# A four-sequence tower kernel: two 128-by-1024 transposes taken from TensorE to VectorE and HBM, and the second linear layer moved

## The chip, the cores and the metric

The kernel runs on the 8 cores of one Trainium2 chip. Each core takes 4 of the 32 sequences of 512 tokens, with all the weights; the cores do not speak to each other. The metric is the device time of the slowest core, in microseconds (us).

The engines are TensorE (PE), VectorE (DVE), ScalarE (ACT) and GpSimd (POOL); SyncE (SP) and ACT issue the plain DMAs, POOL the gathers. SBUF is the memory on the chip, PSUM the banks that PE writes, HBM the memory outside.

## What is computed

```python
h = table[x] * keep[x]                                   # rows of 256
n = layernorm(h)
u, res = split(n @ in_proj_w.T)                          # 512 and 256
u = causal_conv4(u) + conv_b                             # per channel
gated = u * sigmoid(softplus(u @ dt_proj_w.T + dt_proj_b))
s[t] = 0.9 * s[t-1] + 0.1 * gated[t]
h = h + s @ out_proj_w.T + res
n = layernorm(h)
xd = blocks of 32 of n, rounded to the fp6 grid, times the block's scale
h = h + xd @ wd.T + bias                                 # wd: ffn weight, rounded likewise
```

## The kernel before

A sequence is 512 tokens (4 chunks of 128) by 256 features. The program is written out by hand, one instruction stream for each engine, with semaphores between them; the order of the calls at the end of each engine's block is the order in which it runs. The four sequences are interleaved in it: while PE projects one, DVE and ACT normalise and quantise another.

For each sequence s:

- ACT normalises the rows to n1 (`normalise1`), with tokens on the partitions. PE turns them by 8 transposes of 128x128 into the PSUM tile psU (`transpose_n1`), and ACT and DVE split psU into a high and a low part, nT_hi and nT_lo (`split_nT`), so that three fast matmuls stand for one in fp32.
- PE makes the four 128-channel tiles of u (`in_proj`), with sequence 2 and 3 all in the two banks of psU. ACT does the convolution's first tap, DVE the other three (`convolve`), ACT and POOL split u into u_hi and u_lo (`split_u`).
- PE makes z (`dt_proj`), ACT its tanh, DVE the product with u (`gate`), ACT and POOL g_hi and g_lo (`split_g`), and PE the output projection (`out_proj`). DVE does the recurrence (`scan`), and PE adds it and the residual part in psO (`merge`).
- DVE makes h2 and its statistics (`add_h`, `statistics2`, `variance2`), POOL the inverse root, ACT n2 (`normalise2`). DVE quantises: `block_max`, `block_scale`, `inverse_scale`, `round_to_grid`, `dequantise`, which gives xd.
- For sequence 0 and 1 PE turns xd into psU (`transpose_all_xd`), ACT and DVE split it (`split_xT`), and PE does 24 matmuls (`linear`), into psO for sequence 0 and psZ for sequence 1. POOL adds the bias to h2 (`add_bias`), DVE the linear result (`add_linear`), and SP stores (`store`).

The last sequence is done in halves of 256 tokens (`last_dt_proj`, `last_out_proj`, scans with a carry), to shorten what is left at the end. In PE's stream the second linear stands between the two halves' output projections, and the first half's merge is `first_half_merge`, which turns the scanned half with the transpose flag and then adds the residual in the same bank.

psU is a shared place: transposed rows, u's banks, and the last sequence's output projection all go through it, so what writes it waits for who reads it.

Of the kernel before, what the change touches and what calls it, by code (L numbers as in the profile page):

```python
# [24 lines left out]
F32 = mybir.dt.float32  # L25
# [7 lines left out]
P = 128  # L33
# [19 lines left out]
def lm_tower_kernel(nc, x, table, in_wT, small, dt_wT, out_wT, ffn_w, ffn_b, out):  # L53
# [7 lines left out]
    NB = D // BLOCK  # L61
    LAST = NSEQ - 1
# [5 lines left out]
    with ExitStack() as ctx:  # L68
# [9 lines left out]
        def sems(name, count):  # L78
# [33 lines left out]
        xT_2, xT_3 = sb("xT_2", [P, KD, T]), sb("xT_3", [P, KD, T])  # L112

# [21 lines left out]


# [31 lines left out]
                             "var1_ready", "rstd1_ready", "nmr1_ready"))  # L168
        n1_chunk, n1_ready, n1_turned, nT_hi_ready, nT_lo_ready = (
# [88 lines left out]
        def turned_before(s, turn):  # L258
            return NSEQ - 2 + nth_turn(s, turn) - 1
# [12 lines left out]
        def _(sp):  # L272
# [34 lines left out]
        def _(pool):  # L307
# [167 lines left out]
            add_bias(1)  # L475
            split_u(3, 0)
            split_u(3, 1)
            split_u(3, 2)
# [12 lines left out]
        def _(act):  # L491
# [61 lines left out]
            def split_nT(s):  # L553
                act.wait_ge(n1_turned, s)
# [42 lines left out]
            def normalise2(s, part=None):  # L597
# [3 lines left out]
                for c in range(C)[span(part)]:  # L601
                    ins = act.activation(n2[:, c, :], h2_of(s)[:, c, :], ACT.Identity, bias=nmr2[:, c:c + 1],
                                         scale=rstd2[:, c:c + 1])
                ins.then_inc(n2_ready, 1)

            def split_xT(s):
                act.wait_ge(xd_turned, s + 1)
                act.activation(xT_hi[:], psU[:], ACT.Copy).then_inc(xT_hi_ready, 1)
# [89 lines left out]
            split_u(2, 3)  # L698
            split_nT(3)
            split_xT(0)  # L700
# [4 lines left out]
            normalise2(1)  # L705
            split_g(2, 1)
            split_g(2, 2)
            tanh(2, 3)

            first_tap(3, 0)  # L710
            first_tap(3, 1)
            split_g(2, 3)
# [28 lines left out]
        def _(dve):  # L741
# [209 lines left out]
            def dequantise(s, part=None):  # L951
                bs = block_span(part)
                if s > 0:
                    dve.wait_ge(xd_turned, turned_before(s, 0) if s >= 2 else 1)
# [4 lines left out]

            def split_xT(s):  # L960
                dve.wait_ge(xT_hi_ready, s + 1)
                dve.tensor_tensor(xT_lo[:], psU[:], f32(xT_hi[:]), ALU.subtract).then_inc(xT_lo_ready, 1)
# [74 lines left out]
            variance2(1)  # L1037
            split_nT(3)
            split_xT(0)
            gate(2, 0)  # L1040
            gate(2, 1)
            gate(2, 2)
            block_max(1)
            gate(2, 3)
# [4 lines left out]
            convolve(3, 0, 0, 1, 0, 1, 1)  # L1049
            dequantise(1)  # L1050
            add_linear(0)
            scan(2, 0)
            scan(2, 1)
            convolve(3, 2, 2, 3, 2, 3, 3)
# [7 lines left out]
            for half in range(2):  # L1062
                last_gate(half, 0)
                last_gate(half, 1)
            scan(LAST, 0, 0)
            scan(LAST, 1, 0)
            block_max(2)
# [3 lines left out]
            add_linear(1)  # L1071
            add_h(LAST, 0)
            statistics2(LAST, 0)
            last_variance2(0)
            dequantise(2)

            scan(LAST, 0, 1)
            scan(LAST, 1, 1)
            block_max(LAST, 0)
# [22 lines left out]
        def _(pe):  # L1102
# [43 lines left out]
            def transpose_all_xd(s):  # L1146
                pe.wait_ge(xd_ready, s + 1)
                if s == 0:
                    pe.wait_ge(nT_lo_ready, 3)
                else:  # L1150
                    psU_convolved(LAST)
# [41 lines left out]
            def u_bank_free(s, m):  # L1193
# [8 lines left out]
                elif s == 3 and m == 0:  # L1202
                    pe.wait_ge(xT_lo_ready, 1)
# [155 lines left out]
            def first_half_merge():  # L1359

                chunks = range(C)[half_span(0)]
                for d in range(KD):
                    pe.wait_ge(scan_ready[d], nth(LAST, 0))
                    for c in chunks:
                        pe.matmul(psO[:, c, d * P:(d + 1) * P], scanned[:, d, c * P:(c + 1) * P], ident[:],
                                  start=(d == 0 and c == chunks[0]), stop=False, is_transpose=True)
                for c in chunks:
                    ins = residual(LAST, c, start=False, stop=(c == chunks[-1]))
                ins.then_inc(merged[0], 1)

# [106 lines left out]
            transpose_n1(3)  # L1477
            dt_proj(2, (2, 3), (0, 1))
            transpose_all_xd(0)
# [88 lines left out]
```

## Time and profile before

| | us |
|---|---|
| median of 3 runs | 152.54 (152.39 to 153.9) |
| the profiled execution | 154.07 |
| its span on the slowest core | 152.3 |
| spans of the 8 cores | 149.5 to 152.3 |
| PE busy | 135.8 |
| DVE busy | 117.6 |
| POOL busy | 87.5 |
| ACT busy | 83.6 |

The span runs from the first to the last instruction of the slowest core; the execution's time has 1.8 us more around it. Times in a timeline are counted from the start of the span. A matmul's row lasts longer than the distance to the next one, since matmuls overlap; the distance between starts is what one costs.

### The profile page before, as it was taken

To read this page: it belongs to the slowest core of one execution; us is meant where nothing else is said; L and a number is where in the kernel's file an instruction comes from. 1 tells how busy PE (TensorE), PEld (TensorE's weight loads), DVE (VectorE), ACT (ScalarE), POOL (GpSimd) and SP (SyncE) were. 2 spreads that over 40 slices of the span, in tenths; PEclk is the share of its full clock that TensorE was granted. 3 is DMA by queue.
4 is the path that set the end of the run, shared out by engine and by line. 5 is a ranking of instruction groups with operands and counts; after the bars stand their busy time and mean duration, and the time that the engine had idled before them with its cause. 6 is when DMAs were issued, how large, how long until landed. Compare 5 with 4: busy or idle time off the path is not lost.

```text
span 152.3 us, 2217 instructions; the slowest of 8 cores (149.5 to 152.3 us)
## 1 busy us (share of the span) xinstructions
PE 135.8 (89%) x788; PEld 117.4 (77%) x788; DVE 117.6 (77%) x204; ACT 83.6 (55%) x162; POOL 87.5 (57%) x102
## 2 busy tenths in 40 slices
PE   0094997999999999999999899999999989999990
PEld 0083986866878799788889688888999989999770
DVE  0154599999799998989999843899999255997950
ACT  3254469387899762499953259453432496005620
POOL 5752746957979975939993603649436075040260
PEclk9998699999999999999999999999999999999998
DMA  4867135701400013000000000000300000030016
GB/s 44 237 92 244 49 98 144 97 2 39 104 2 2 0 49 94 0 0 0 0 4 0 0 0 0 0 4 0 138 0 0 0 4 2 4 138 0 2 64 211
DMA packets 5035, 7.12 MB, mean 47 GB/s; under 512 B 800, under 2 KB 3744, under 8 KB 5024
## 3 DMA queue, kind: packets, MB, share of 16 engines
q1 hardware_dynamic: 4112, 4.86, 11.5%
q0 software_dynamic: 768, 2.11, 6.0%
q8 instruction: 6, 0.10, 0.2%
q14 instruction: 5, 0.04, 0.1%
q10 hardware_dynamic: 144, 0.01, 0.1%
HBM read 4.88 MB, written 2.10 MB: 46 GB/s over the span
## 4 chain that ended last, share of the span: by engine, by line
PE 57%; DVE 24%; DMA 5%; ACT 4%; issue 4%; POOL 3%; DVEq 0%; ACTq 0%
DVE u L854 10%; DMA rows<-table,ids 3%; PE psT L1308 2%; PE psT L1312 2%; PE psT L1309 2%; POOL rows L325 2%; PE psU L1213 2%; PE psZ L1243 2%; PE psO L1328 2%; PE psO L1424 2%; PE psO L1330 2%; PE psO L1329 2%; PE psT L1238 2%; PE psU L1220 2%; PE psT L1237 2%
## 5 line engine op out<-in xcount | busy, mean ns | idle before, releaser
L374 POOL TENSOR_TENSOR u_lo<-u,u_hi 128x512 fp32r<-128x512 f32 x16 | 21.7, 1367 | 11.1 <-ACT u_hi L571 11.0
L854 DVE SCALAR_TENSOR_TENSOR u<-psU,smalls,u 128x511 f32<-128x511 f32 (+2 forms) x36 | 25.8, 744 | 1.4 <-ACT u L564 0.8
L380 POOL TENSOR_TENSOR g_lo<-g,g_hi 128x512 fp32r<-128x512 f32 x12 | 15.9, 1334 | 13.0 <-ACT g_hi L582 12.9
L325 POOL DMA_INDIRECT rows<-table,ids x16 | 17.0, 1064 | 5.7 <-issue 4.0
L571 ACT ACTIVATE u_hi<-u 128x512 fp32r<-128x512 f32 x16 | 10.0, 630 | 11.4 <-DVE u L854 11.4
L564 ACT ACTIVATE u<-psU,smalls 128x512 f32<-128x512 f32 x12 | 9.2, 775 | 6.3 <-PE psU L1220 5.6
L1107 PE MATMUL psZ<-ident 128*128 128x128 f32 x20 | 4.2, 388 | 7.7 <-DMA rows<-table,ids 7.7
L1237 PE MATMUL psZ<-u_hi,dt_hi 128*128 128x512 f32 x24 | 9.7, 406 | 1.2 <-ACT u_hi L571 1.2
L1107 PEld LDWEIGHTS psZ<-ident 128*128 128x128 f32 x20 | 3.9, 299 | 7.7 <-issue 7.7
L518 ACT ACTIVATE rows<-rows 128x256 f32<-128x256 f32 x16 | 7.8, 503 | 3.6 <-DMA rows<-table,ids 3.6
L1237 PE MATMUL psT<-u_hi,dt_hi 128*128 128x512 f32 x24 | 9.7, 403 | 0.0
L1328 PE MATMUL psO<-in_hi,nT_hi 128*128 128x256 f32 x32 | 9.6, 300 | 0.0
L1308 PE MATMUL psT<-g_hi,ow_hi 128*128 128x512 f32 x24 | 9.6, 400 | 0.0
L1238 PE MATMUL psT<-u_hi,dt_lo 128*128 128x512 f32 x24 | 9.5, 397 | 0.0
L1309 PE MATMUL psT<-g_hi,ow_lo 128*128 128x512 f32 x24 | 9.5, 396 | 0.0
L1312 PE MATMUL psT<-g_lo,ow_hi 128*128 128x512 f32 x24 | 9.5, 396 | 0.0
L1238 PE MATMUL psZ<-u_hi,dt_lo 128*128 128x512 f32 x24 | 9.5, 396 | 0.0
L534 ACT ACTIVATE n<-rows,nmr,rstd 128x256 f32<-128x256 f32 x14 | 7.4, 590 | 3.6 <-POOL nmr L367 3.1
L1329 PE MATMUL psO<-in_lo,nT_hi 128*128 128x256 f32 x32 | 9.0, 282 | 0.0
L854 DVE SCALAR_TENSOR_TENSOR u<-psO,smalls,u 128x511 f32<-128x511 f32 (+2 forms) x12 | 8.7, 743 | 0.5 <-ACT u L564 0.2
L1330 PE MATMUL psO<-in_hi,nT_lo 128*128 128x256 f32 x32 | 9.0, 281 | 0.0
L404 POOL TENSOR_TENSOR rstd<-ve,neg_half 128x2 f32<-128x2 f32 x2 | 2.3, 1148 | 11.0 <-DVE ve L924 11.0
(207 smaller groups left out, 445.7 us busy)
## 6 DMA issues: line engine op xcount, KB each, us to landing
dt_stage<-dt_wT SPq DMA_DIRECT2D x4, 256.0 KB, 3.5
out<-h SPq DMA_DIRECT2D x2, 512.0 KB, 3.2
g<-in_wT SPq DMA_DIRECT2D x2, 384.0 KB, 5.2
ow_stage<-out_wT SPq DMA_DIRECT2D x1, 512.0 KB, 4.7
out<-h SPq DMA_DIRECT2D x2, 256.0 KB, 2.3
rows<-table,ids POOLq DMA_INDIRECT x16, 2.9
h<-ffn_w SPq DMA_DIRECT2D x1, 256.0 KB, 6.3
out<-dt_stage SPq DMA_DIRECT2D x1, 256.0 KB, 2.4
```

Of the source, the lines that this page charges most:

```text
L325: pool.indirect_dma_start(out=rows[:, s, c, :], out_offset=None, in_=table, in_offset=at).then_inc(done, 16)
L374: pool.tensor_tensor(u_lo[:, m, :], u[:, m, :], f32(u_hi[:, m, :]), ALU.subtract).then_inc(u_lo_ready[m], 1)
L380: pool.tensor_tensor(g_lo[:, m, :], g[:, m, :], f32(g_hi[:, m, :]), ALU.subtract).then_inc(g_lo_ready[m], 1)
L854: dve.scalar_tensor_tensor(u[:, m, back:T], u_psum_tile(s, m)[:, 0:T - back], conv_w[:, m, TAPS - 1 - back:TAPS - back], u[:, m, back:T], ...
L1237: pe.matmul(z_psum_tile(m), dt_hi[:, k, o], u_hi[:, k, :], start=(k == 0), stop=False)
L1238: pe.matmul(z_psum_tile(m), dt_lo[:, k, o], u_hi[:, k, :], start=False, stop=False)
L1308: pe.matmul(psT[:, d, :], ow_hi[:, k, o], g_hi[:, k, :], start=(k == 0), stop=False)
L1309: pe.matmul(psT[:, d, :], ow_lo[:, k, o], g_hi[:, k, :], start=False, stop=False)
L1312: ins = pe.matmul(psT[:, d, :], ow_hi[:, k, o], g_lo[:, k, :], start=False, stop=(k == M - 1))
L1328: pe.matmul(psO[:, c, :], nT_hi[:, s % 2, k, t], in_hi[:, k, RES], start=(start and k == 0), stop=False)
L1329: pe.matmul(psO[:, c, :], nT_hi[:, s % 2, k, t], in_lo[:, k, RES], start=False, stop=False)
L1330: ins = pe.matmul(psO[:, c, :], nT_lo[:, s % 2, k, t], in_hi[:, k, RES], start=False, stop=(stop and k == KD - 1))
```

## The change

Two of the sets of 8 transposes leave PE: those of n1 for the last sequence and those of xd for the first. In their place:

- ACT writes n1 of the last sequence, and n2 of the first, in blocks of 32 columns (views `n1_blocks`, `n2_blocks`), so that xd comes out in the same order.
- DVE turns each 32x32 block (`turn_n1`, `turn_blocks`: one instruction over 128x1024 each), from SBUF to SBUF, into xT_2's and linear_copy's memory.
- The turned rows are written to HBM by one DMA each: n by SP, x by ACT (`write_turned`). Four DMAs on SP read them back, each into 32 partitions, with the blocks now in their places (`load_blocks`); together this is the whole transpose.
- `split_nT(3)` and `split_xT(0)` read the loaded tiles in SBUF, no longer psU.

Then the order changes:

- On PE, `linear(0)` goes from ahead of `in_proj(3, 0)` to behind `out_proj(2)`. `linear(1)` goes from between the two halves' output projections to behind the second one and its residual. `first_half_merge` is gone; `last_residual(0)` and `last_merge(0)` do its work, the latter without the transpose flag. The transposes of xd(2) both come behind `last_merge(1)`, the bias rows behind them.
- On ACT, `split_xT(0)` comes behind `tanh(2, 3)` and `split_g(2, 2)`, and `normalise2(1)` behind the first two first taps of sequence 3.
- On POOL, `add_bias(1)` comes behind `split_u(3, 1)`.
- On DVE, `split_xT(0)` comes behind the gates of sequence 2, the four quantising steps of sequence 1 behind the first convolution of sequence 3, `add_linear(0)` behind the scans. In the tail, `add_h(LAST, 0)` comes straight behind the first half's scans, `add_linear(1)` behind `dequantise(2)`.

The first place is DVE's stream from the gates of sequence 2 to sequence 3's second convolution (g: gate; u<-psU: convolution; amax, bscale, brecip, q: the quantising of sequence 1; xd: its dequantise; scanned: scan; h<-h,psO: add_linear). Before:

```order
L863 SCALAR_TENSOR_TENSOR g<-psT,u 128x512
L929 TENSOR_REDUCE amax<-n 128x32
L863 SCALAR_TENSOR_TENSOR g<-psT,u 128x512
L935 TENSOR_SCALAR bscale<-amax 128x32
L941 RECIPROCAL brecip<-bscale 128x32
L948 SCALAR_TENSOR_TENSOR q<-n,brecip 128x1024
L854 SCALAR_TENSOR_TENSOR u<-psU,smalls,u 128x511
...
L956 SCALAR_TENSOR_TENSOR xd<-q,bscale 128x1024
L969 TENSOR_TENSOR h<-h,psO 128x1024
L883 SCALAR_TENSOR_TENSOR scanned<-decay,psT 128x512 x2
L854 SCALAR_TENSOR_TENSOR u<-psU,smalls,u 128x511
```

And now:

```order
L938 SCALAR_TENSOR_TENSOR g<-psT,u 128x512 x2
L1046 TENSOR_TENSOR xT_lo<-xT,xT_hi 128x1024
L929 SCALAR_TENSOR_TENSOR u<-psU,smalls,u 128x511
...
L1004 TENSOR_REDUCE amax<-n 128x32
L1010 TENSOR_SCALAR bscale<-amax 128x32
L1016 RECIPROCAL brecip<-bscale 128x32
L1023 SCALAR_TENSOR_TENSOR q<-n,brecip 128x1024
L958 SCALAR_TENSOR_TENSOR scanned<-decay,psT 128x512 x2
L1054 TENSOR_TENSOR h<-h,psO 128x1024
L1033 SCALAR_TENSOR_TENSOR xd<-q,bscale 128x1024
L929 SCALAR_TENSOR_TENSOR u<-psU,smalls,u 128x511
```

The xT_lo row, which reads xT now, follows the four gates; the rows from amax to q stand behind the convolution and ahead of the scans.

The second place is POOL's stream at the same time (g_lo, u_lo: the low parts of sequences 2 and 3; h<-h,bias: add_bias(1)). Before:

```order
L399 TENSOR_TENSOR nmr<-nm,rstd 128x4
L380 TENSOR_TENSOR g_lo<-g,g_hi 128x512 x4
L412 TENSOR_TENSOR h<-h,bias 128x1024
L374 TENSOR_TENSOR u_lo<-u,u_hi 128x512 x4
L393 TENSOR_TENSOR nm<-mv,minus 128x4
```

And now:

```order
L440 TENSOR_TENSOR nmr<-nm,rstd 128x4
L421 TENSOR_TENSOR g_lo<-g,g_hi 128x512 x4
L415 TENSOR_TENSOR u_lo<-u,u_hi 128x512 x2
L455 TENSOR_TENSOR h<-h,bias 128x1024
L415 TENSOR_TENSOR u_lo<-u,u_hi 128x512 x2
L434 TENSOR_TENSOR nm<-mv,minus 128x4
```

The bias row has moved behind two of the four u_lo.

The third place is DVE's stream in the last sequence, from the last gate's scan on (scanned<-decay,psU: first half; scanned<-decay,scanned,psU: second half; h<-h,psZ: add_linear(1); dt_stage<-rows,psO: add_h(LAST)). Before:

```order
L883 SCALAR_TENSOR_TENSOR scanned<-decay,psU 128x256 x2
L929 TENSOR_REDUCE amax<-n 128x32
L935 TENSOR_SCALAR bscale<-amax 128x32
L941 RECIPROCAL brecip<-bscale 128x32
L948 SCALAR_TENSOR_TENSOR q<-n,brecip 128x1024
L969 TENSOR_TENSOR h<-h,psZ 128x1024
L892 TENSOR_TENSOR dt_stage<-rows,psO 128x512
L906 BN_STATS stats<-dt_stage 128x6 x2
...
L956 SCALAR_TENSOR_TENSOR xd<-q,bscale 128x1024
L883 SCALAR_TENSOR_TENSOR scanned<-decay,scanned,psU 128x256 x2
```

And now:

```order
L958 SCALAR_TENSOR_TENSOR scanned<-decay,psU 128x256 x2
L967 TENSOR_TENSOR dt_stage<-rows,psO 128x512
L981 BN_STATS stats<-dt_stage 128x6 x2
...
L1004 TENSOR_REDUCE amax<-n 128x32
L1010 TENSOR_SCALAR bscale<-amax 128x32
L1016 RECIPROCAL brecip<-bscale 128x32
L1023 SCALAR_TENSOR_TENSOR q<-n,brecip 128x1024
L958 SCALAR_TENSOR_TENSOR scanned<-decay,scanned,psU 128x256 x2
L1033 SCALAR_TENSOR_TENSOR xd<-q,bscale 128x1024
L1054 TENSOR_TENSOR h<-h,psZ 128x1024
```

add_h of the first half follows the first scans directly, ahead of amax to q of sequence 2, and add_linear(1) has come behind the second scans.

The diff, cut to what the order rows do not show:

```diff
+        xT = sb("xT", [P, C * D])
+        turned_n = nc.dram_tensor("turned_n", (P, C * D), F32, kind="Internal").ap()
+        turned_x = nc.dram_tensor("turned_x", (P, C * D), F32, kind="Internal").ap()
...
+            def load_blocks(to, turned, loaded):
+                for q in range(QUARTERS):
+                    blocks = turned.rearrange("(a j) (q n) -> q j a n", a=QUARTERS, q=QUARTERS)[q]
+                    sp.dma_start(to[q * BLOCK:(q + 1) * BLOCK, :].rearrange("j (a n) -> j a n", a=QUARTERS),
+                                 blocks).then_inc(loaded, 16)
+            def reorder_n():
+                sp.wait_ge(n_turned, 1)
+                sp.dma_start(turned_n, n_blocks).then_inc(n_written, 16)
+                sp.wait_ge(n_written, 16)
+                load_blocks(nT, turned_n, nT_loaded)
+            def reorder_x():
+                sp.wait_ge(x_written, 16)
+                load_blocks(xT, turned_x, xT_loaded)
...
+            reorder_n()
+            reorder_x()
             sp.wait_ge(result_ready, 1)
             store(0)
...
             def last_inverse_root2(half):
...
+                if half == 0:
+                    pool.wait_ge(n2_ready, LAST)
...
             def split_nT(s):
+                if s == LAST:
+                    act.wait_ge(nT_loaded, QUARTERS * 16)
+                    act.wait_ge(merged[1], s - 1)
+                    act.activation(by_token(nT_hi[:, s % 2]), nT_by_token, ACT.Copy).then_inc(nT_hi_ready, 1)
+                    return
...
+            def write_turned():
+                act.wait_ge(x_turned, 1)
+                act.dma_start(turned_x, x_blocks).then_inc(x_written, 16)
...
+                act.wait_ge(xT_loaded, QUARTERS * 16)
+                act.activation(by_token(xT_hi[:]), xT_by_token, ACT.Copy).then_inc(xT_hi_ready, 1)
...
             split_u(2, 3)
+            write_turned()
             split_nT(3)
-            split_xT(0)
...
+            def turn_n1():
+                dve.wait_ge(n1_ready, NSEQ)
+                dve.transpose(n_blocks, flat(n1[:])).then_inc(n_turned, 1)
...
+            def turn_blocks():
+                dve.wait_ge(xd_ready, 1)
+                dve.transpose(x_blocks, flat(xd[:])).then_inc(x_turned, 1)
...
             dequantise(0)
+            turn_n1()
             convolve(2, 2, 2, 3, 2, 3, 3)
+            turn_blocks()
             add_h(1, 0)
...
-                elif s == 3 and m == 0:
-                    pe.wait_ge(xT_lo_ready, 1)
+                elif s == 3 and m < 2:
+                    pe.wait_ge(u_ready[m + 2], 3)
...
-            transpose_n1(3)
             dt_proj(2, (2, 3), (0, 1))
-            transpose_all_xd(0)
             for m in range(M):
                 dt_proj(2, (m,), (2, 3))
-            linear(0)
...
             out_proj(2)
+            linear(0)
...
             last_out_proj(0)
-            linear(1)
-            first_half_merge()
+            last_residual(0)
+            last_merge(0)
             last_out_proj(1)
             last_residual(1)
+            linear(1)
+            last_merge(1)
+            transpose_xd(2, 0)
+            transpose_xd(2, 1)
             pe.wait_ge(bias_split_ready, 1)
             bias_rows(2, 0)
             bias_rows(2, 1)
-            transpose_xd(2, 0)
-            last_merge(1)
-            transpose_xd(2, 1)
```

## Rows read from the trace of the kernel before

**Rows 1.** The page's line of engines: busy us, share of span, instructions.
```profile
PE 135.8 (89%) x788; PEld 117.4 (77%) x788; DVE 117.6 (77%) x204; ACT 83.6 (55%) x162; POOL 87.5 (57%) x102
```
**Rows 2.** Timeline of PE, 82 to 97 us: start, duration, line, operation, [idle<-releaser].
```profile
82.60 0.27 PE L1330 MATMUL psO<-in_hi,nT_lo 128*128 128x256 f32 x1
...
83.71 0.48 PE L1237 MATMUL psT<-u_hi,dt_hi 128*128 128x512 f32 x1
...
87.22 1.06 PE L1154 MATMUL psU<-ident,xd 128*128 128x128 f32 x8 [0.46 <-DVE nT_lo L843]
...
93.73 0.28 PE L1394 MATMUL psO<-ffn_hi,xT_hi 128*128 128x256 f32 x1
...
96.60 0.39 PE L1213 MATMUL psU<-nT_hi,in_hi 128*128 128x512 f32 x1
```
**Rows 3.** Timeline of PE, 110 to 115 us.
```profile
110.66 0.60 PE L1349 MATMUL psO<-ident,scanned 128*128 128x128 f32 x4
...
114.40 1.03 PE L1154 MATMUL psU<-ident,xd 128*128 128x128 f32 x8
```
**Rows 4.** Timeline of DVE, 97 to 114 us.
```profile
97.40 0.96 DVE L935 TENSOR_SCALAR bscale<-amax 128x32 f32<-128x32 f32 x1
...
99.94 4.28 DVE L854 SCALAR_TENSOR_TENSOR u<-psU,smalls,u 128x511 f32<-128x511 f32 x6
104.14 1.77 DVE L956 SCALAR_TENSOR_TENSOR xd<-q,bscale 128x1024 f32<-128x1024 fp8e4 x1
...
109.21 4.25 DVE L854 SCALAR_TENSOR_TENSOR u<-psU,smalls,u 128x511 f32<-128x511 f32 x6
113.38 0.68 DVE L892 TENSOR_TENSOR h<-rows,psO 128x512 f32<-128x512 f32 x1
```
**Rows 5.** Timeline of DVE, 127 to 139 us.
```profile
127.50 1.26 DVE L883 TENSOR_TENSOR_SCAN scanned<-decay,psU 128x256 f32<-128x256 f32 x2 [2.04 <-PE psU L1295]
128.68 1.20 DVE L929 TENSOR_REDUCE amax<-n 128x32 f32<-128x1024 f32 x1
...
131.66 1.21 DVE L969 TENSOR_TENSOR h<-h,psZ 128x1024 f32<-128x1024 f32 x1
...
134.72 1.22 DVE L956 SCALAR_TENSOR_TENSOR xd<-q,bscale 128x1024 f32<-128x1024 fp8e4 x1
...
137.93 0.69 DVE L929 TENSOR_REDUCE amax<-n 128x16 f32<-128x512 f32 x1 [0.70 <-ACT n L602]
138.67 0.69 DVE L892 TENSOR_TENSOR dt_stage<-rows,psO 128x512 f32<-128x512 f32 x1
```
**Rows 6.** Timeline of DVE at 78.5 us.
```profile
78.52 4.27 DVE L854 SCALAR_TENSOR_TENSOR u<-psU,smalls,u 128x511 f32<-128x511 f32 x6
```
**Rows 7.** The page's DMA issues (count, KB, us to landing), then SP's line 281.
```profile
dt_stage<-dt_wT SPq DMA_DIRECT2D x4, 256.0 KB, 3.5
out<-h SPq DMA_DIRECT2D x2, 512.0 KB, 3.2
...
out<-dt_stage SPq DMA_DIRECT2D x2, 128.0 KB, 2.4
bias<-ffn_b SPq DMA_DIRECT2D x1, 128.0 KB, 6.3
...
L281 SPq DMA_DIRECT2D dt_stage<-dt_wT x4: 327/380/434, 8.6 to 12.9; - x4
```
**Rows 8.** Timeline of ACT, 88 to 100 us.
```profile
88.32 1.03 ACT L608 ACTIVATE xT_hi<-psU 128x1024 fp32r<-128x1024 f32 x1 [3.29 <-PE psU L1154]
...
99.13 1.45 ACT L564 ACTIVATE u<-psU,smalls 128x512 f32<-128x512 f32 x2 [2.37 <-PE psU L1220]
```
**Rows 9.** Timeline of POOL, 95 to 105 us.
```profile
95.78 2.55 POOL L380 TENSOR_TENSOR g_lo<-g,g_hi 128x512 fp32r<-128x512 f32 x2 [2.08 <-ACT g_hi L582]
...
102.42 2.40 POOL L412 TENSOR_TENSOR h<-h,bias 128x1024 f32<-128x1024 f32 x1
```
**Rows 10.** Timeline of PE at 137.6 us.
```profile
137.58 1.06 PE L1376 MATMUL psO<-ident,scanned 128*128 128x128 f32 x8
```

More of the change, by code:

```diff
@@ L61, in lm_tower_kernel @@
     NB = D // BLOCK
+    QUARTERS = P // BLOCK
     LAST = NSEQ - 1
@@ L168, in lm_tower_kernel @@
                              "var1_ready", "rstd1_ready", "nmr1_ready"))
+        n_turned, n_written, nT_loaded, x_turned, x_written, xT_loaded = (
+            sem(n) for n in ("n_turned", "n_written", "nT_loaded", "x_turned", "x_written", "xT_loaded"))
         n1_chunk, n1_ready, n1_turned, nT_hi_ready, nT_lo_ready = (
@@ L474, in _ @@
             split_g(2, 3)
-            add_bias(1)
             split_u(3, 0)
             split_u(3, 1)
+            add_bias(1)
             split_u(3, 2)
@@ L539, in normalise1 @@
                     act.wait_ge(first_turned, 2)
+                if s == LAST:
+                    for c in range(C):
+                        ins = normalise_chunk(s, c, n1_blocks[:, :, :, c, :],
+                                              h[:, s, c, :].rearrange("p (k q j) -> p k q j", k=KD, q=QUARTERS))
+                    ins.then_inc(n1_ready, 1)
+                    return
                 for c in range(C):
@@ L704, in _ @@
             tanh(2, 2)
-            normalise2(1)
             split_g(2, 1)
+            tanh(2, 3)
             split_g(2, 2)
-            tanh(2, 3)
+            split_xT(0)
+            split_g(2, 3)
             first_tap(3, 0)
             first_tap(3, 1)
-            split_g(2, 3)
+            normalise2(1)
             split_u(3, 0)
@@ L952, in dequantise @@
                 bs = block_span(part)
-                if s > 0:
-                    dve.wait_ge(xd_turned, turned_before(s, 0) if s >= 2 else 1)
+                if s == 1:
+                    dve.wait_ge(x_turned, 1)
+                elif s > 1:
+                    dve.wait_ge(xd_turned, turned_before(s, 0))
                 dve.wait_ge(q_ready, nth(s, part))
@@ L1037, in _ @@
             variance2(1)
+            gate(2, 0)
             split_nT(3)
-            split_xT(0)
-            gate(2, 0)
             gate(2, 1)
             gate(2, 2)
+            gate(2, 3)
+            split_xT(0)
+            convolve(3, 0, 0, 1, 0, 1, 1)
             block_max(1)
-            gate(2, 3)
             block_scale(1)
@@ L1047, in _ @@
             round_to_grid(1)
-            convolve(3, 0, 0, 1, 0, 1, 1)
-            dequantise(1)
-            add_linear(0)
             scan(2, 0)
             scan(2, 1)
+            add_linear(0)
+            dequantise(1)
             convolve(3, 2, 2, 3, 2, 3, 3)
@@ L1061, in _ @@
             split_bias()
-            for half in range(2):
-                last_gate(half, 0)
-                last_gate(half, 1)
+            last_gate(0, 0)
+            last_gate(0, 1)
+            last_gate(1, 0)
+            last_gate(1, 1)
             scan(LAST, 0, 0)
             scan(LAST, 1, 0)
+            add_h(LAST, 0)
+            statistics2(LAST, 0)
+            last_variance2(0)
             block_max(2)
@@ L1070, in _ @@
             round_to_grid(2)
[L1071 to L1075, printed above, removed]
             scan(LAST, 0, 1)
             scan(LAST, 1, 1)
+            dequantise(2)
+            add_linear(1)
             block_max(LAST, 0)
@@ L1144, in transpose_weight, with transpose_second_xd @@
                 ins.then_inc(ffn_turned, 1)
[L1146 to L1151, printed above, removed]
+            def transpose_second_xd():
+                pe.wait_ge(xd_ready, 2)
+                psU_convolved(LAST)
                 for c in range(C):
@@ L1357, in last_residual @@
                     residual(LAST, c, start=(c % (C // 2) == 0), stop=False)
[L1359 to L1369, printed above, removed]
             def last_merge(half):
```

39 lines of the change are left out of this document (32 added, 7 removed).

## Prediction

> **What bounds the kernel now.** I read the page first: TensorE (PE) is busy 89% of the span, no other engine over 77% [rows 1]. The timeline of PE then shows matmuls issued back to back; from 82 to 116 us the one stop is 0.46 us, ahead of eight transposes [rows 2, 3]. So what leaves PE there shortens the kernel, if those who feed PE keep up. The feeder is VectorE (DVE): its convolution of the second two channel tiles of sequence 3 ends at 113.4 us [rows 4], and PE needs it at 114.4, when it transposes xd(1) into the bank that this convolution reads [rows 3]. The slack is 1.0 us. That is the place to follow.
>
> **What leaves PE.** The eight transposes of n1(3): the matmul ahead of them is issued at 82.60, and the next would be at 82.72 (0.12 apart, as linear(0) issues its 24 from 93.73 to 96.60); the first one behind them comes at 83.71 [rows 2]. That is 1.0 us. The eight of xd(0) cost the same, and the 0.46 us ahead of them, a wait for psU, goes too: 1.45. Together 2.45 us. linear(0) is only moved, so in_proj(3, 0) now starts where linear(0) did, at 93.73 - 2.45 = 91.3 instead of 96.60.
>
> **What DVE has more to do.** Two block transposes of 128x1024. No row shows one. The nearest is the reduction that reads the same 128x1024 from SBUF, 1.20 us; from above, the scan at 1.26 for two times 256 columns, so 2.5 for 1024 [rows 5]. I take 1.2, since the reduction too passes over each element once. turn_n1 stands where the convolution of sequence 2 began, from 78.5 to 79.75; this convolution (4.2 us, [rows 6]) then ends at 83.95 and turn_blocks at 85.15.
>
> **The two round trips.** No row has one; the pieces are in [rows 7]. Writing 512 KB takes 3.2 us from issue to landing. SP issues the loads 0.4 us apart, so the fourth 1.2 us behind the first. A 128 KB load lies between the 128 KB store (2.4 us) and the bias load that queued behind two others (6.3); I take 3.0, near the weight loads (3.5 for 256 KB). A trip is then 3.2 + 0.1 + 1.2 + 3.0 = 7.5 us, between 6.9 and 10.8.
> - n goes from 79.8 to 87.3; ACT's copy takes 1.0 [rows 8], so nT_hi stands at 88.4. PE asks at 91.3: 2.9 us of cover. nT_lo (DVE, about 90.7) is asked for eight matmuls later.
> - x goes from 85.2 to 92.7. On ACT split_xT(0) now stands behind tanh(2, 3) and split_g(2, 2). PE ends z(2, 3) at 91.3; with 0.3 in the queue and two operations of 0.7 [rows 8] ACT is free at 93.0. So x has 0.3 us to spare.
>
> The ten new DMAs cost nothing else: nine stand on SP ahead of store(0), which waits until beyond 109 us, and ACT's one stands ahead of split_nT(3), which waits for n anyway. The 32-element blocks in which ACT now writes n1 and n2 I cost at nothing: both are done before DVE asks.
>
> **The lock.** DVE operations with two operands in SBUF stand still while GpSimd (POOL) runs a long operation. dequantise takes 1.22 us with POOL idle [rows 5], but 1.77 at 104.14, under add_bias(1), and ends 1.1 us after it [rows 4, 9]; block_scale takes 0.96 at 97.40 under two g_lo and ends when they do. The convolutions, with one operand in PSUM, keep their time. No row has round_to_grid under a long POOL operation. I take it to wait like dequantise, which has the same form, and the transposes, with one operand, not to.
>
> The Trainium skill (SBUF — State Buffer, Who interferes with whom) calls this an exclusive lock: two SBUF inputs, or a two-port copy form, contend with a GpSimd operation that reads SBUF, and whoever starts first keeps it for the whole instruction. By that rule round_to_grid waits for all that is left of add_bias, and the sum is the one below; by the rows alone it could also be the first rival's.
>
> split_xT(0) now reads xT from SBUF, not psU, so it joins these. It could start at 94.0; POOL is then in g_lo(2, 2), from about 93.5 and 1.28 long [rows 9]. DVE runs it from 94.8 to 95.95, and the first convolution of sequence 3 from 95.95 to 100.15, against 99.94 to 104.14 [rows 4]: 4.0 us earlier.
>
> **What stands in DVE's way after that.** Block_max, block_scale, inverse_scale and round_to_grid of sequence 1 now come behind this convolution; before, they stood among the gates, where DVE had waits. Their own time is 131.66 - 128.68 = 3.0 us (the same four for sequence 2, [rows 5]). And add_bias(1), before run under the convolution, is now issued behind u_lo(3, 1): ACT's u_hi of 0.7 and u_lo of 1.3 after the convolution's end, so from 102.2 to 104.6 (2.40, [rows 9]). round_to_grid arrives at 102.6 (block_scale waits too, for u_lo), stands until 104.6 and ends at 105.8. Then scan(2), add_linear(0) and dequantise(1): 109.21 - 104.14 = 5.07 before, of which 0.55 was lock, so 4.5: to 110.3. The second convolution (4.2) ends at 114.5, against 113.4.
>
> PE loses its gain here in two waits: merge(2), due at 110.66 - 2.45 = 108.2 [rows 3], needs psO from add_linear(0), until 109.2; and the transposes of xd(1), due at 114.40 - 2.45 = 111.95, need the convolution: 114.6 instead of 114.4. **So far +0.2 us.** In one line for DVE: 4.0 us earlier, less 3.0 moved in, less 2.6 of lock, plus 0.55 of lock that dequantise no longer meets, is 1.1 later, and the slack was 1.0.
>
> **The end.** Up to last_out_proj(0) the work is the same again. Before, DVE's scan starts at 127.50 and add_h of the last half at 138.67 [rows 5]: 11.2 us, 0.7 of them a wait for ACT, so 10.5 of work. The same operations stand between these two now, in another order: add_h(3, 0) straight behind the scan. But PE does last_residual(0) first (12 matmuls of 0.12: 1.4 us) and then last_merge(0) in the form without the transpose flag, 0.9 as at 137.58 [rows 10]; that ends 1.1 us after the scan. 10.5 + 1.1 = 11.6: **+0.4 us**. linear(1) is hidden: residual, out_proj, residual and linear are 72 matmuls of 0.12, with the merge 9.5 us, so it ends at 137.0; DVE wants it in add_linear(1), 1.1 + 0.6 ahead of add_h at 139.1, so at 137.4. Were that cover gone, each us of it would be one of the end.
>
> **Sum.** +0.6 us. The profiled execution's own time is 154.07, its span of 152.3 and 1.8 around it: 154.7 after. The median of the runs is 152.54, 1.5 below; I set the change on that: 153.1 us.
>
> **Rivals.**
> - *No lock in round_to_grid* (add_bias falls beside the scan, or the two run side by side). For it: no row shows this operation held. Against: dequantise, of the same form. Without any of these waits DVE's convolution starts at 95.3 and the second ends at 95.3 + 4.2 + 3.0 + 4.5 + 4.2 = 111.2; PE's own 111.95 decides, and 2.45 - 0.4 = 2.05 us stay: 150.5 us. It counts as soon as the wait falls under 0.5 us.
> - *x comes late* (the other side). Each us of landing beyond 93.8 goes through split_xT, the first taps and the DVE chain one to one. With a load of 6.3 us, as bias in [rows 7], x lands at 96.0: +2.2. With transposes of 2.5 us it lands at 95.3: +1.5. Together with the +0.6 that is 155.3 or 154.6; say 154.9. It is slower by over 1% from a landing of 94.7 on, 2 us behind the estimate. For it: all eight cores load at once. Against: 512 KB stores from all cores landed in 3.2 us. The Trainium skill (VectorE: DVE Perf Modes, The three transpose paths) has 311 ns for a 128x128 bf16 transpose on DVE; eight would be an estimate of 2.5 us, and the time by that alone 154.6. No run yet shows the operation.
> - *The change does nothing at all* is the forecast's own case, by way of a new wait.
>
> **How the numbers follow.** Forecast 0.50, no lock 0.27, late x 0.23. One per cent, about what a measurement of this kernel tells from no change, is 1.5 us: faster is below 151.0, slower above 154.1. The first rival is faster (0.27), the second slower (0.23), the forecast, good for 152.0 to 154.0, is within (0.50). The range from 150.4 to 154.9 leaves out the later half of the late landings and little at the other end.
>
> **What would show it.** Right: round_to_grid of sequence 1 takes near 3 us and ends 1.2 after add_bias(1); PE waits for DVE ahead of merge(2) and ahead of xd(1)'s transposes, at 114 to 115 us; it doesn't wait at in_proj(3, 0); DVE waits about 1 us for last_merge(0) between scan and add_h. Wrong towards faster: xd(1)'s transposes at 112. Wrong towards slower: ACT's split_xT(0) waits for a DMA beyond 94 us, or STREAM_TRANSPOSE takes well over 1.2 us.

## The result, and the profile after

The changed kernel takes 154.65 us (median), the kernel before, beside it on the same chip, 153.29: a ratio of 1.0087, 95% interval 1.0061 to 1.0114. That is 1.3 us slower: inside the range that was given, and twice the 0.6 us forecast. The forecast of 153.1 stood on 152.54 for the kernel before, 0.75 less than it took here, so the ratio is what can be compared: 0.4% slower was forecast, 0.9% measured. By itself 154.65 lies beyond 154.1, where the prediction lets "slower" begin, and the interval reaches past one per cent; that the change stays within it is likely, not certain.

The page's line of engines, to be read beside [rows 1]:

```profile
PE 135.1 (88%) x776; PEld 116.6 (76%) x776; DVE 121.2 (79%) x206; ACT 83.4 (55%) x162; POOL 87.3 (57%) x102
```
DVE's busy time is 3.6 us longer, though its two transposes take 2.5. Most of the rest is waiting that is counted as busy, as the timeline of DVE (core 2, the slowest, as in the rows of before) shows. Columns as in [rows 4].

```profile
76.30 1.48 DVE L1033 SCALAR_TENSOR_TENSOR xd<-q,bscale 128x1024 f32<-128x1024 fp8e4 x1
77.71 1.23 DVE L910 STREAM_TRANSPOSE xT<-n 128x1024 f32<-128x1024 f32 x1
...
83.03 1.23 DVE L1039 STREAM_TRANSPOSE linear_copy<-xd 128x1024 f32<-128x1024 f32 x1
...
94.54 1.64 DVE L1046 TENSOR_TENSOR xT_lo<-xT,xT_hi 128x1024 fp32r<-128x1024 f32 x1 [0.81 <-ACT xT_hi L674]
96.10 4.27 DVE L929 SCALAR_TENSOR_TENSOR u<-psU,smalls,u 128x511 f32<-128x511 f32 x6
...
102.86 2.98 DVE L1023 SCALAR_TENSOR_TENSOR q<-n,brecip 128x1024 fp8e4<-128x1024 f32 x1
...
109.13 1.21 DVE L1033 SCALAR_TENSOR_TENSOR xd<-q,bscale 128x1024 f32<-128x1024 fp8e4 x1
110.26 4.27 DVE L929 SCALAR_TENSOR_TENSOR u<-psU,smalls,u 128x511 f32<-128x511 f32 x6
...
127.89 1.26 DVE L958 TENSOR_TENSOR_SCAN scanned<-decay,psU 128x256 f32<-128x256 f32 x2 [2.02 <-PE psU L1380]
...
130.22 0.69 DVE L967 TENSOR_TENSOR dt_stage<-rows,psO 128x512 f32<-128x512 f32 x1 [1.06 <-PE psO L1449]
...
139.29 0.67 DVE L967 TENSOR_TENSOR dt_stage<-rows,psO 128x512 f32<-128x512 f32 x1
```
round_to_grid(1) (L1023) takes 2.98 us. In the kernel before it took 1.23:

```profile
98.78 1.23 DVE L948 SCALAR_TENSOR_TENSOR q<-n,brecip 128x1024 fp8e4<-128x1024 f32 x1
```
dequantise(1), 1.77 in [rows 4], is down to 1.21. The timeline of POOL names the work beside them:

```profile
92.54 4.79 POOL L421 TENSOR_TENSOR g_lo<-g,g_hi 128x512 fp32r<-128x512 f32 x3 [0.18 <-ACT g_hi L636]
99.67 2.73 POOL L415 TENSOR_TENSOR u_lo<-u,u_hi 128x512 fp32r<-128x512 f32 x2 [2.35 <-ACT u_hi L625]
102.36 2.40 POOL L455 TENSOR_TENSOR h<-h,bias 128x1024 f32<-128x1024 f32 x1
```
add_bias(1) runs from 102.36 to 104.76; round_to_grid ends 1.1 us behind it, at 105.84. This is what the forecast calls the lock; experiment 1 tests it. The timeline of PE then shows the two waits that the forecast names, ahead of merge(2) and ahead of xd(1)'s transposes:

```profile
109.26 0.66 PE L1434 MATMUL psO<-ident,scanned 128*128 128x128 f32 x4 [1.61 <-DVE h L1054]
...
114.68 1.07 PE L1239 MATMUL psU<-ident,xd 128*128 128x128 f32 x8 [1.46 <-DVE u L929]
```
What the forecast does not name is in the timeline of ACT:

```profile
84.29 0.34 ACTq L666 DMA_DIRECT2D turned_x<-linear_copy  x1
87.73 1.06 ACT L606 ACTIVATE nT_hi<-xT 128x1024 fp32r<-128x1024 f32 x1 [3.96 <-DMA xT<-turned_n]
88.70 1.22 ACT L630 ACTIVATE psZ<-psZ,gate_b 128x512 f32<-128x512 f32 x2
...
93.46 1.05 ACT L674 ACTIVATE xT_hi<-xT 128x1024 fp32r<-128x1024 f32 x1
```
ACT stands 3.96 us for n's loads, with tanh(2, 0) (L630) behind it; split_xT(0) (L674) then waits for nothing. And the chain of waits (start, us, what) runs through n's trip, not x's:

```profile
78.97 2.62 DMA turned_n<-xT
...
82.93 4.78 DMA xT<-turned_n
...
88.70 0.65 ACT psZ L630
```

**A ruler for what follows.** The cores reach dequantise(0) at different times (74.5 to 77.1 us before the change). So I measure from its start on DVE to the start of PE's transposes of xd(1): "the distance". In the kernel before, on core 2, it starts here:

```profile
77.11 1.48 DVE L956 SCALAR_TENSOR_TENSOR xd<-q,bscale 128x1024 f32<-128x1024 fp8e4 x1
```
The transposes start at 114.40 [rows 3], so the distance on core 2 was 114.40 - 77.11 = 37.29 us before, and 37.3 on all eight cores. Now it is 114.68 - 76.30 = 38.38 on core 2, and over the cores, with the start of ACT's copy nT_hi (n has landed) on the same ruler:

| core | 0 | 1 | 2 | 3 | 4 | 5 | 6 | 7 |
|---|---|---|---|---|---|---|---|---|
| nT_hi starts at | 10.71 | 11.24 | 11.43 | 9.84 | 11.42 | 11.00 | 11.08 | 10.29 |
| distance | 37.64 | 38.37 | 38.38 | 36.76 | 38.35 | 37.93 | 38.02 | 37.22 |

The difference is 26.93 on seven cores (27.13 on core 1, where ACT waits 0.44 for x too). So between these landings, 9.8 to 11.4, whatever n is late comes out at PE one to one. By this two cores are faster than before, three up to 0.73 us slower and three 1.1 us slower; and the slowest core makes the time.

From the scan at 127.89 to add_h at 139.29 it is 11.40 us, against 11.17 in [rows 5]. So core 2 loses 1.09 in the middle and 0.23 in the tail: 1.3 us, about the size of the whole result (0.1 more lies between the transposes and the scan). In the profiled execution the span grew by only 0.6, since core 2 began dequantise(0) 0.81 earlier.

### The profile page after: what moved, and what is told of

The parts are those of the page before. It is cut to its first block, busy times and chain, and to the rows that moved or that the text cites. A ratio compares the mean times of both kernels' runs of the same rounds, so it can differ in the third digit from the quotient of the medians.

```text
span 152.9 us, 2204 instructions; the slowest of 8 cores (149.4 to 152.9 us)
## 1 busy us (share of the span) xinstructions
PE 135.1 (88%) x776; PEld 116.6 (76%) x776; DVE 121.2 (79%) x206; ACT 83.4 (55%) x162; POOL 87.3 (57%) x102
## 4 chain that ended last, share of the span: by engine, by line
PE 41%; DVE 30%; DMA 9%; issue 7%; ACT 6%; POOL 3%; SPq 1%; DVEq 0%
DVE u L929 13%; DMA rows<-table,ids 3%; DMA xT<-turned_n 3%; PE psZ L1497 2%; DVE scanned L958 2%; POOL rows L366 2%; PE psO L1497 2%; DMA turned_n<-xT 2%; DVE xd L1033 2%; DVE amax L1004 2%; PE psZ L1328 1%; PE psU L1380 1%; PE psO L1413 1%; PE psO L1414 1%; PE psO L1415 1%
## 5 line engine op out<-in xcount | busy, mean ns | idle before, releaser
L415 POOL TENSOR_TENSOR u_lo<-u,u_hi 128x512 fp32r<-128x512 f32 x16 | 20.8, 1308 | 19.3 <-ACT u_hi L625 19.1
L421 POOL TENSOR_TENSOR g_lo<-g,g_hi 128x512 fp32r<-128x512 f32 x12 | 17.1, 1435 | 4.8 <-ACT g_hi L636 4.7
L1195 PE MATMUL psZ<-ident 128*128 128x128 f32 x20 | 4.8, 428 | 7.6 <-DMA rows<-table,ids 7.6
L1195 PEld LDWEIGHTS psZ<-ident 128*128 128x128 f32 x20 | 4.5, 331 | 7.5 <-issue 7.5
L1328 PE MATMUL psT<-u_lo,dt_hi 128*128 128x512 f32 x24 | 8.5, 397 | 0.0
```

Of the source, the lines that this page charges most:

```text
L415: pool.tensor_tensor(u_lo[:, m, :], u[:, m, :], f32(u_hi[:, m, :]), ALU.subtract).then_inc(u_lo_ready[m], 1)
L421: pool.tensor_tensor(g_lo[:, m, :], g[:, m, :], f32(g_hi[:, m, :]), ALU.subtract).then_inc(g_lo_ready[m], 1)
L1328: ins = pe.matmul(z_psum_tile(m), dt_hi[:, k, m * P:(m + 1) * P], u_lo[:, k, :], start=False, stop=(k == M - 1))
```

## Experiments

All ratios are to the kernel before, run beside each on the same chip.

### 1. add_bias(1) out of the way

```diff
 # POOL
             split_g(2, 3)
             split_u(3, 0)
             split_u(3, 1)
-            add_bias(1)
             split_u(3, 2)
             split_u(3, 3)
             inverse_root2(2)
+            add_bias(1)
```


> The changed kernel with one line moved: POOL's add_bias(1) behind inverse_root2(2), where POOL and DVE's two-operand steps do not meet. Theory of the lock: round_to_grid of sequence 1 falls from 2.98 us to 1.2, DVE's second convolution and the transposes of xd(1) come 1.8 to 2.0 us earlier (112.8 instead of 114.7 in the trace), and the time falls by about 1.9 us, to 152.7, a little under the kernel before. Rival, late n or x alone: round_to_grid is short, but the time moves by under 0.5 us, because PE then waits for something else.

151.80 us, ratio 0.9883 (0.984 to 0.9926). round_to_grid(1) on core 0, in DVE's timeline:

```profile
103.12 1.23 DVE L1023 SCALAR_TENSOR_TENSOR q<-n,brecip 128x1024 fp8e4<-128x1024 f32 x1
```
From nT_hi to the transposes it is now 25.19 us instead of 26.93: the lock costs 1.74. The distances are 35.0 to 36.4; what spread is left is n's landing (9.8 to 11.2). On core 2 the distance is 35.01, and PE's wait there is almost gone:

```profile
109.87 1.06 PE L1239 MATMUL psU<-ident,xd 128*128 128x128 f32 x8 [0.17 <-DVE u L929]
```
One moved POOL operation turns the changed kernel from slower to faster than before. The time fell by 2.0%, some 3 us, which is more than the lock's 1.74 and the 1.9 expected. In this execution n also landed earlier, at 10.3 on average against 10.9; that makes 0.5 of the rest, and what is left of it stays open.

### 2. n's split behind the first two tanh on ACT

```diff
 # ACT
-            split_nT(3)
             tanh(2, 0)
             tanh(2, 1)
+            split_nT(3)
```


> The changed kernel with ACT's split_nT(3) moved behind tanh(2, 0) and tanh(2, 1). Theory of late n on ACT's queue: the first gate of sequence 2 no longer starts at 89.4 us, when n has landed (87.7) and been copied, but near 88; sequence 3's first convolution starts 0.8 to 1.0 us earlier than 96.1, and the time falls by 0.8 to 1.0 us, to about 153.7. Rival, x is what is late: the gates move, but split_xT(0) then waits for x's landing (about 93.3) and the convolution and the time stay within 0.3 us.

154.45 us, ratio 1.0056 (1.0026 to 1.0086). The first gate no longer waits for n, but nT_hi now starts 12.0 us after dequantise(0) on every core, later than any n landed, and DVE, which also takes its operations in order, now waits for nT_hi (core 6):

```profile
87.70 0.66 DVE L938 SCALAR_TENSOR_TENSOR g<-psZ,u 128x512 f32<-128x512 f32 x1
89.75 1.23 DVE L915 TENSOR_TENSOR nT_lo<-xT,nT_hi 128x1024 fp32r<-128x1024 f32 x1 [1.40 <-ACT nT_hi L606]
90.90 0.69 DVE L938 SCALAR_TENSOR_TENSOR g<-psZ,u 128x512 f32<-128x512 f32 x1
```
The second gate stands behind nT_lo. The distance is 37.8 on seven cores (38.47 on core 5, where x is 0.91 late). So it no longer depends on n's landing, which shows the way by which it did. The expected 0.8 to 1.0 us is not there (0.3% under the changed kernel, with intervals that overlap), since the split was moved past two operations on one engine and none on the other.

### 3. Edits 1 and 2 together

> Both moves together. If the lock and late n are the two places where PE's 2.45 us went, the transposes of xd(1) start where PE itself allows, near 111.5 to 112 us, and the time is 2.5 to 3 us under the changed kernel: 151.7 to 152.1, about 1% under the kernel before. If one of the two hides the other, the sum is no better than the larger alone, about 152.7.

152.76 us, ratio 0.9918 (0.9885 to 0.9951). The distance is 36.03 on most cores: 37.79 - 36.03 = 1.76, the lock again. ACT waits for x on cores 2, 3 and 4 (0.37, 1.54 and 0.27 us), and core 3 is at 37.33. It isn't better than edit 1 alone, which is the second case of the expectation.

### 4. The tail alone

The kernel before, with only the change's order at the end:

```diff
 # PE
             last_out_proj(0)
-            linear(1)
-            first_half_merge()
+            last_residual(0)
+            last_merge(0)
             last_out_proj(1)
             last_residual(1)
+            linear(1)
+            last_merge(1)
 ...
 # DVE
             scan(LAST, 1, 0)
+            add_h(LAST, 0)
+            statistics2(LAST, 0)
+            last_variance2(0)
             block_max(2)
 ...
```


> The kernel before with the tail alone as in the change: linear(1) behind the second half's out_proj and residual, last_residual(0) and last_merge(0) for first_half_merge, and DVE's, POOL's and PE's order that goes with it. By the prediction's term: DVE waits 1.1 us for last_merge(0) behind its first scans, 11.4 to 11.6 us instead of 11.2 from scan to the last add_h, and 0.2 to 0.4 us more in time (153.5 to 153.7 against a kernel before of about 153.3). Rival: moving linear(1) off the path brings something, and the time is under the kernel before.

153.43 us, ratio 1.0009 (0.9977 to 1.0041). DVE's timeline from the scan to the last add_h:

```profile
126.92 1.27 DVE L885 TENSOR_TENSOR_SCAN scanned<-decay,psU 128x256 f32<-128x256 f32 x2 [2.00 <-PE psU L1297]
129.25 0.69 DVE L894 TENSOR_TENSOR dt_stage<-rows,psO 128x512 f32<-128x512 f32 x1 [1.06 <-PE psO L1378]
...
138.32 0.68 DVE L894 TENSOR_TENSOR dt_stage<-rows,psO 128x512 f32<-128x512 f32 x1
```
138.32 - 126.92 = 11.40, as in the changed kernel. The tail costs 0.23 us by the rows, too little for the ratio to show.

### 5. n's split later on both engines, and add_bias(1) late

Edits 1 and 2, and on DVE:

```diff
             gate(2, 0)
-            split_nT(3)
             gate(2, 1)
+            split_nT(3)
```


> The POOL order of the run with add_bias(1) moved, and the split of sequence 3's normalised rows moved on BOTH engines: on ACT behind tanh(2,0) and tanh(2,1), on DVE behind gate(2,1). Theory (the round trip of n costs time only because the split stands ahead of tanh and gate in ACT's and DVE's queues, and POOL's hold on round_to_grid(1) costs 1.74 us): the second transposes of xd start at one and the same distance from dequantise(0) on every core whose x is in time, no longer at distances that differ by 1.4 us; the run with both edits had 36.0 us there with 1.40 us of waiting on DVE for nT_hi in it, so 34.6 to 35.2 us now, and a median 2.0 to 2.8 us under the changed kernel (ratio to the kernel before 0.978 to 0.992). Rival (the x trip is the next wait, since split_xT(0) stands behind gate(2,3) on DVE and its load lands late on some cores): 35.5 to 36.5 us on the slowest core, with a wait of 0.5 to 1.5 us of ACT's xT_hi for the load of x, and no gain over the run with add_bias(1) alone (ratio 0.988). Rival (PE has its own bound there): 34.85 us on all cores, with the second transposes of xd waiting for nothing.

152.56 us, ratio 0.9933 (0.9902 to 0.9964). The distance is 35.8 on cores 0 to 5, at one value as expected, but 0.6 us above the highest that was expected. Cores 0 and 3 show what sets it; split_xT(0) in DVE's timeline of each:

```profile
93.58 2.05 DVE L1046 TENSOR_TENSOR xT_lo<-xT,xT_hi 128x1024 fp32r<-128x1024 f32 x1 [1.07 <-ACT xT_hi L674]
```
```profile
92.36 1.39 DVE L1046 TENSOR_TENSOR xT_lo<-xT,xT_hi 128x1024 fp32r<-128x1024 f32 x1 [1.73 <-ACT xT_hi L674]
```
On the ruler it starts at 17.02 and 17.67 and ends at 19.07 and 19.06: the earlier one only stands longer, under POOL's four g_lo. On cores 6 and 7 x was late, and there the rival holds, with longer waits than it had named. ACT on core 6:

```profile
94.00 1.06 ACT L674 ACTIVATE xT_hi<-xT 128x1024 fp32r<-128x1024 f32 x1 [3.18 <-DMA xT<-turned_x]
```
The distances there are 38.62 and 37.82. Write and loads of x took 5.5 and 3.6 us on core 6. n too was later there than in the changed kernel (nT_hi at 12.57, after a wait of 0.48). The late x exists, in some executions and on some cores; it is not what the changed kernel's own profile shows.

### 6. n's loads without x's write beside them

```diff
 # ACT
-            write_turned()
             split_nT(3)
+            write_turned()
```


> The changed kernel with the issue of x's write moved on ACT behind the split of n, so that n's loads move alone. Theory (x's write, 4.5 us long, runs while n's four loads do and makes the last of them take 4.8 us): nT_hi starts at most 9.8 us after dequantise(0) on every core, where the changed kernel had 9.8 to 11.4; the last load of n takes under 3.6 us. x then lands about 3.5 us later and split_xT(0) waits for it, so the time is no better: 155 to 157 us. Rival (the loads of n are slow by themselves, by the scattered rows or by the queue): nT_hi still starts 10.3 to 11.4 us after dequantise(0) on most cores, and the last load still takes 4 us or more.

154.84 us in the one execution. The page's DMA issues from 76 to 104 us, core 2 (count, KB, median us to landing):

```profile
xT<-turned_n SPq DMA_DIRECT2D x4, 128.0 KB, 3.0
turned_x<-linear_copy ACTq DMA_DIRECT2D x1, 512.0 KB, 2.7
```
In the changed kernel the same two had:

```profile
xT<-turned_n SPq DMA_DIRECT2D x4, 128.0 KB, 3.7
turned_x<-linear_copy ACTq DMA_DIRECT2D x1, 512.0 KB, 4.5
```
nT_hi starts at 9.80 to 10.87, mean 10.2, against 9.84 to 11.43, mean 10.9. That is 0.7 less, but it does not show that the overlap makes n late. Experiments 1 and 9 have the same overlap, and there nT_hi starts at 9.82 to 11.21, mean 10.3, and at 9.80 to 11.65, mean 10.7. The expected 9.8 stands on two cores only; what delays the last load on the others by up to 1 us stays open.

What the run does show is the other direction: x's write takes 2.6 to 2.7 us on every core here, and 2.9 to 4.7 beside n's loads in the changed kernel. ACT then waits 1.4 to 1.8 us for x, and the distance is 38.0 to 39.0: what n wins x loses. The time is just under the 155 to 157 expected.

### 7. n without its trip

```diff
 # SP: reorder_n
-                sp.dma_start(turned_n, n_blocks).then_inc(n_written, 16)
-                sp.wait_ge(n_written, 16)
-                load_blocks(nT, turned_n, nT_loaded)
 # ACT: split_nT(3)
-                    act.wait_ge(nT_loaded, QUARTERS * 16)
+                    act.wait_ge(n_turned, 1)
 # ACT, DVE: nT_by_token read from n_blocks
```


> The changed kernel without the trip of the normalised rows through HBM: split_nT(3) reads the block-transposed rows straight from SBUF, so sequence 3 is computed from rows in the wrong place; x's trip stays. Nothing else changes. Theory (n's landing passes to the second transposes of xd one to one through ACT's queue; the trip has no cover on ACT): nT_hi waits for no load; the transposes come 36.0 to 36.6 us after dequantise(0) on every core instead of 36.8 to 38.4, and the time falls by 1.0 to 1.8 us against the changed kernel, to a ratio of 0.997 to 1.003 to the kernel before. Rival (x's trip or the convolution behind split_xT(0) sets the place, n's trip is hidden): 37.5 us or more on most cores and no more than 0.5 us gained. x's own load should land 0.5 to 2 us earlier, since n's loads no longer run beside its write.

153.65 us, ratio 0.9997 (0.9957 to 1.0038): 0.9% under the changed kernel, as expected. nT_hi starts at 8.4, and now tanh(2, 0) waits for PE, at 10.0 on the ruler (core 1):

```profile
84.92 1.06 ACT L604 ACTIVATE nT_hi<-xT 128x1024 fp32r<-128x1024 f32 x1 [0.95 <-DVE linear_copy L1037]
86.50 0.66 ACT L628 ACTIVATE psZ<-psZ,gate_b 128x512 f32<-128x512 f32 x1 [0.52 <-PE psZ L1326]
```
So on ACT n is free of charge only up to a landing of 10.0 - 1.1 = 8.9 us after dequantise(0). The distance has two values: 36.2 on cores 1, 5 and 7, and 37.35 on the others. split_xT(0) on cores 1 and 6:

```profile
92.91 1.23 DVE L1044 TENSOR_TENSOR xT_lo<-xT,xT_hi 128x1024 fp32r<-128x1024 f32 x1 [0.80 <-ACT xT_hi L672]
```
```profile
92.42 2.17 DVE L1044 TENSOR_TENSOR xT_lo<-xT,xT_hi 128x1024 fp32r<-128x1024 f32 x1 [1.10 <-ACT xT_hi L672]
```
It starts at 16.42 on core 1 and at 16.68 on core 6; 0.26 us later on the way in is 1.2 later on the way out (17.65 and 18.85), since in between POOL had begun the next g_lo. The expectation had the first value alone. x's write, with no loads of n beside it, takes 2.6 to 2.8 us on every core.

### 8. x alone

Edit 1, with n1(3) turned by PE as before (transpose_n1(3) behind merge(1, 1), the splits reading psU).

> The run with add_bias(1) moved, with the normalised rows of sequence 3 turned by TensorE again as before the change: only x goes through HBM. Theory (n's trip had no cover on ACT, and takes n's loads away from beside x's write): nT_hi waits for no load; x alone lands 15.3 to 16.4 us after dequantise(0), as it did in the run where n stayed; the second transposes of xd come 34.5 to 35.7 us after it (36.2 to 37.4 in that run, less the 1.74 us of POOL's hold), where the run with add_bias(1) alone had 35.0 to 36.4; ratio to the kernel before 0.980 to 0.988. Rival (TensorE is what n's trip relieved: its 1.0 us of transposes and its wait for psU stand in the path again): 35.7 us or more on all cores, DVE waiting for TensorE's psU between the first convolution of sequence 3 and the second, ratio 0.988 to 0.996. Rival (split_xT(0) is held by POOL's last g_lo, so x's landing does not matter): xT_lo ends at one distance on all cores and takes over 1.23 us where x is early.

152.37 us, ratio 0.9922 (0.9886 to 0.9958). The distance is 35.8 on all eight cores, and PE waits for nothing there (core 1):

```profile
113.29 1.03 PE L1222 MATMUL psU<-ident,xd 128*128 128x128 f32 x8
```
With PE as the bound this measures the forecast's PE terms: 37.30 - 35.79 = 1.5 for xd(0)'s transposes and their wait. The first rival, PE in the path again, is the right one, without the wait that it named. Giving up n's trip costs nothing that can be seen in the time, and no core depends on a landing.

### 9. The old tail

Edit 1, with the end ordered as before the change.

> The run with add_bias(1) moved, with the last half's merge, the second linear and DVE's last part ordered as before the change. Theory (that part costs 0.23 us, as the run with the tail alone had 11.40 instead of 11.17 us from the first scan of the last half to the last add_h): 11.17 us there again, and 0.1 to 0.4 us under the run with add_bias(1) alone, ratio to the kernel before 0.984 to 0.990. Rival (the tail hides what the earlier part brings or takes: it was ordered for other times): 11.4 us or more there, and a ratio of 0.990 or more.

152.39 us, ratio 0.9926 (0.9895 to 0.9958). From scan to add_h it is 125.97 to 137.11, 11.14 us, as expected; the expected gain in time is not there. n and x landed late on cores 4 and 5 (distances 37.84 and 37.54), which is more than the tail's 0.23. Core 3, where both were early and the timeline of PE shows no wait, stands at 34.97: 2.3 under the kernel before, where the forecast's PE terms are 2.45.

### 10. add_bias(1) late in the kernel before

```diff
 # POOL, in the kernel before
-            add_bias(1)
             split_u(3, 0)
 ...
             inverse_root2(2)
+            add_bias(1)
```


> The kernel before with add_bias(1) moved on POOL behind inverse_root2(2), as in the fastest run so far; nothing of the change. Theory (the 1.74 us that this move took off the changed kernel were a hold that the change itself brought, since it moved quantise(1) under add_bias(1); in the kernel before, add_bias(1) only stands over dequantise(1), 1.77 us instead of 1.22, which TensorE does not wait for): dequantise(1) takes 1.22 us, the second transposes of xd still come 37.3 us after dequantise(0), ratio 0.997 to 1.003. Rival (the hold already cost time before, and the move helps any kernel): 36.8 us or less, ratio 0.988 to 0.996.

153.42 us, ratio 0.9984 (0.9949 to 1.002), distance 37.3 on all cores. dequantise(1) is not down to 1.22, for u_lo(3, 0) takes add_bias's place beside it; DVE's and POOL's timelines:

```profile
103.73 1.76 DVE L956 SCALAR_TENSOR_TENSOR xd<-q,bscale 128x1024 f32<-128x1024 fp8e4 x1
```
```profile
103.12 3.54 POOL L374 TENSOR_TENSOR u_lo<-u,u_hi 128x512 fp32r<-128x512 f32 x2 [1.06 <-ACT u_hi L571]
```
So this run did not take the small hold of before away; it shows no gain from edit 1 without the change, in the distance or, to half a per cent, in the time. The 1.74 us came with the change.

### 11. x alone and the old tail

Edits 8 and 9 together.

> The run with x alone (add_bias(1) moved, n turned by TensorE) with the tail ordered as before the change: the two parts that the runs so far show to bring nothing are out, so what is left of the change is x's trip, linear(0) behind out_proj(2), and quantise(1) moved. Theory (the parts add: the second transposes of xd 1.5 us earlier than before the change on every core, 35.8 instead of 37.3 us after dequantise(0), and the tail at its old 11.17 us): 1.5 us less than the kernel before on the slowest core, ratio 0.986 to 0.992, and no core's transposes later than 36.0 us unless x lands over 16.4 us after dequantise(0). Rival (a late landing of x on some core sets the time of most executions, so TensorE's 35.8 us is not reached): a core at 36.5 us or more with a wait of ACT for x, ratio 0.992 to 0.998.

152.06 us, ratio 0.989 (0.9829 to 0.9951), distance 35.8 on all cores: 1.5 us less than before on each, as expected. The intervals of 1, 3, 5, 8, 9 and 11 overlap, so these six are not ranked by time. By the rows, 8 and 11 are the ones in which no core waits for a landing.

## Why the forecast was right, and where it was not

**Right: what bounds, and PE's 2.45 us.** 1.5 of it stands in experiment 8, for xd(0) alone. All of it stands in experiment 1 on core 2: without its last wait the distance would be 35.01 - 0.17 = 34.84, which is 2.45 under 37.29. PE does not wait at in_proj(3, 0).

**Right: the DVE transposes at 1.2.** 1.23 each, with no hold. The Trainium skill (VectorE: DVE Perf Modes, The three transpose paths) has 311 ns for a 128x128 bf16 square; an estimate of 2.5 us came from it for eight. One instruction over the whole 128x1024 took half of that, and the row decides.

**Right: the lock in round_to_grid.** Forecast 3.2 us with the wait, measured 2.98; without add_bias(1) beside it, 1.23, and 1.74 us come back at PE (experiment 1). The rule in the Trainium skill (SBUF — State Buffer, Who interferes with whom), that the one that starts first holds the other off for its whole instruction, agrees with this (add_bias(1) started 0.50 ahead, and round_to_grid ended 1.1 behind it) and with the steps of split_xT(0) in experiments 5 and 7. The first rival (no lock) falls: it would have been 150.5.

**Wrong: "2.9 us of cover" for n.** That step asked only when PE wants nT_hi (91.3 in its frame). But ACT's split_nT(3) stands ahead of tanh(2, 0), and PE has psZ ready for that at 10.0 on the ruler, 87.1 in the forecast's frame. With n landing at 87.3 and a copy of 1.0, the forecast's own numbers had tanh held by 1.3 us; the cover was negative. Gates, POOL's g_lo, split_xT(0) and DVE's convolution all follow. With the landing at 10.2 as forecast this error alone would not have shown: xT_hi starts 5.7 us behind nT_hi on five cores, so at 15.9, just where the forecast has ACT free for it (93.0 in its frame). That the two agree is luck.

**Wrong: the size of the load.** 3.0 us was taken for the fourth load; it took 4.78 on core 2 of the changed kernel. n's write, taken at 3.2, was 2.62 and gave 0.6 of that back. Why the last load takes so long is not shown (experiment 6). n landed at 9.8 to 11.4 on the ruler, forecast 10.2. Because the landing passes one to one, this is the miss in the sum: at 10.2 the distance would be 10.2 + 26.9 = 37.1, against 37.5 forecast; at 11.4 it is 38.4. The term "so far +0.2" was +1.1 on the slowest core and +0.5 in the mean.

**Roughly right: the tail.** +0.4 forecast, +0.23 measured, the wait for last_merge(0) 1.06 for 1.1.

**The late x.** Nothing but 0.44 us on core 1 of the changed kernel's profile; up to 3.18 in experiment 5. As a mechanism it stands, and n is the trip that was late. So the second rival had the right kind of delay on the wrong trip, and by the ratio the result lies between the forecast (0.4%) and this rival (1.5%).

## What to carry to other kernels

When a wait is moved onto an engine's queue, the cover is not the time until the value's reader wants it, but the time until anything behind the wait on that same engine is wanted. A trip through HBM on the path should be costed on the slowest core, since n's landing scattered by over 1 us between the cores of one execution (experiments 1, 6 and 9 too). After moving a two-operand SBUF operation on DVE, look what POOL then runs beside it: here one POOL line took back 1.74 of the 2.45 us that the transposes had freed on PE.

## What the runs showed that I had not expected

- The hold works like a gate with steps: split_xT(0) started 0.26 us later and ended 1.2 us later (experiment 7), or started 0.65 earlier and ended at the same time (experiment 5).
- A 512 KB write that overlaps four 128 KB loads can be slowed much: x's write took 2.6 to 2.8 us on every core where it ran apart from n's loads (experiments 6, 7, 8 and 11), and 2.9 to 4.7 beside them in the changed kernel. That the loads are slowed by it is not shown.
- The scatter of landings between cores, 1.6 us for n in one execution, is larger than the whole effect of the change. Between PE, DVE and ACT the same distance repeats within 0.05 us on all cores.
